# A graph network of four layers on one core: the third attention of the last layer by ordered edges, and no mask in the first aggregation

**Profile.** How to read it: one execution, slowest core, us unless ns; L and a number is a source line. 1 busy time by engine, 2 the same in 40 slices (tenths; PEclk the granted TensorE clock), 3 DMA queues, 4 the chain that set the end, 5 groups by cost and what they waited for, 6 DMA issues and landing times. The chain is left out here.

```text
span 11224.8 us, 120573 instructions
## 1 busy us (share of the span) xinstructions
PE 7045.3 (63%) x25982; PEld 4738.4 (42%) x25982; DVE 6051.5 (54%) x22165; ACT 2213.5 (20%) x7236; POOL 5190.0 (46%) x4764
## 2 busy tenths in 40 slices
PE   0455554773668679967976646689666366275538
PEld 0344443342566447645633324466444244123425
DVE  0566665996723241124435575441377577786633
ACT  0111110120100110011020010013277277243002
POOL 0788885373710450053007747400177276054746
PEclk9999999875587789678986666689877677697558
DMA  8222221130242465063056725400167367332237
GB/s 338 0 0 0 0 0 8 69 122 32 103 135 86 162 202 133 17 200 125 20 221 207 197 83 156 108 9 11 50 185 174 87 185 170 103 93 62 48 83 246
DMA packets 942026, 1188.28 MB, mean 106 GB/s; under 512 B 379296, under 2 KB 757754, under 8 KB 926641
## 3 DMA queue, kind: packets, MB, share of 16 engines
q0 software_dynamic: 313840, 482.96, 19.1%
q1 hardware_dynamic: 602214, 676.81, 18.5%
q10 hardware_dynamic: 25488, 23.21, 0.6%
HBM read 860.27 MB, written 322.23 MB: 105 GB/s over the span
## 5 line engine op out<-in xcount | busy, mean ns | idle before, releaser
L1991 POOL DMA_INDIRECT order_table<-order_records,order_place_place x672 | 660.0, 982 | 250.1 <-issue 217.0
L752 POOL DMA_INDIRECT edge_weights<-build_merged,build_cell x416 | 651.6, 1566 | 154.1 <-issue 137.0
L752 POOL DMA_INDIRECT edge_counts<-build_merged,build_cell x416 | 646.4, 1554 | 137.0 <-issue 104.2
L353 POOL IOTA f_gate_ranks<- 128x8 int32 (+2 forms) x4 | 0.6, 138 | 1321.4 <-POOLq L172 1311.7
L2432 PE MATMUL l_sums_acc<-l_sums_term,l_sums_hot 128*128 128x257 f32 x928 | 407.4, 590 | 205.1 <-issue 197.1
L2224 PE MATMUL l_scores_own_q<-l_scores_q_in,l_scores_hot 128*128 128x256 f32 x928 | 385.3, 569 | 214.4 <-DVE l_scores_hot L2238 102.0
L2420 POOL DMA_INDIRECT l_sums_v_in<-value_rows,l_source_rows x464 | 450.9, 972 | 145.4 <-issue 92.1
L2212 POOL DMA_INDIRECT l_scores_k_in<-key_rows,l_source_rows x464 | 447.1, 964 | 147.8 <-issue 128.0
L773 PE MATMUL build_keyrow<-identity,build_keycol 128*128 128x128 f32 x416 | 197.3, 474 | 492.1 <-DVE build_keycol L841 492.1
L2006 PE MATMUL order_place_found<-order_place_snap,order_place_low_turned 128*128 128x200 f32 (+1 forms) x1344 | 467.7, 441 | 0.0
L780 PE MATMUL build_sums<-build_addend,build_same 128*128 128x2 f32 x832 | 244.2, 363 | 354.5 <-DVE build_same L855 354.5
(11 more groups left out here) (875 smaller groups left out, 19517.3 us busy)
## 6 DMA issues: line engine op xcount, KB each, us to landing
order_place_rows<-order_key_rows SPq DMA_DIRECT2D x42, 2048.0 KB
edge_counts<-clear_fill SPq DMA_DIRECT2D x10, 4002.5 KB, 50.0
edge_weights<-clear_fill SPq DMA_DIRECT2D x10, 4002.5 KB, 91.5
l_sum_block_in<-edge_counts SPq DMA_DIRECT2D x25, 1600.0 KB
l_sum_block_in<-edge_weights SPq DMA_DIRECT2D x25, 1600.0 KB, 8.1
l_2s_count_in<-edge_counts SPq DMA_DIRECT2D x150, 256.0 KB, 2.6
order_part<-l_sums_total SPq DMA_DIRECT2D x232, 132.0 KB, 2.5
order_part<-l_0p_total SPq DMA_DIRECT2D x232, 132.0 KB
```

The costliest lines, as they stand in the source:

```text
L752: pool.indirect_dma_start(out=table, out_offset=bass.IndirectOffsetOnAxis(ap=cell[g][:, k, n:n + 1], axis=0), in_=merged[g][:, k, n:n + 1] ...
L1991: pool.indirect_dma_start(out=order.table, out_offset=bass.IndirectOffsetOnAxis(ap=place[:, c:c + 1], axis=0), in_=records[:, c, :], in_of ...
```

**Timings so far.**

| | us |
|---|---|
| median of 3 runs | 11262.31 (11258.99 to 11272.95) |
| the profiled execution, its own time | 11226.5 |
| its span in the profile | 11224.8 |
| PE busy | 7045.3 (63%) |
| DVE busy | 6051.5 (54%) |
| POOL busy | 5190.0 (46%) |
| ACT busy | 2213.5 (20%) |

**Reference program.**

```python
def gat_conv(x, W, att_src, att_dst, bias, src, dst, heads, out_ch, concat):
    xh = (x @ W).reshape(n, heads, out_ch)
    a_s = jnp.einsum('nhc,hc->nh', xh, att_src)
    a_d = jnp.einsum('nhc,hc->nh', xh, att_dst)
    e = a_s[src] + a_d[dst]
    e = jnp.where(e > 0, e, NEG_SLOPE * e)
    m = jax.ops.segment_max(e, dst, num_segments=n)
    e = jnp.exp(e - m[dst])
    denom = jax.ops.segment_sum(e, dst, num_segments=n)
    alpha = e / (denom[dst] + 1e-16)
    msg = xh[src] * alpha[:, :, None]
    out = jax.ops.segment_sum(msg, dst, num_segments=n)
    ...
    return out + bias
```

**Patch.** The third attention calls `attend_edges` with one head of width 256, with its own tables of rows (258 wide) and pieces in memory, over the same ordered edges as the first two; `add=True` makes the closing stage add the result to the residual. The mask, its transposes and its stores leave `aggregate`. The dense attention's functions are removed. The number of semaphores held before a clearing block is put between two stages falls from 100 to 55.

```diff
-    MOST = 100
+    MOST = 55
...
-def aggregate(nc, st, stage, table, src, finish, mask):
+def aggregate(nc, st, stage, table, src, finish):
...
-                    if mask is not None and t >= 2:
-                        store_mask(t - 2)
...
-                    for c, w in groups if mask is not None else ():
-                        if n >= 4:
-                            pe.wait_ge(compared, n - 3)
-                        for j in range(w):
-                            last = nc.tensor.transpose(turned[:, n % 4, j * P:(j + 1) * P], block_in[:, t % 3, c + j, :], st.ident[:, :])
-                        last.then_inc(transposed, 1)
-                        n += 1
...
-                    if mask is not None:
-                        mask_tile(t)
                     dve.wait_ge(multiplied, t + 1)
                     finish(nc, link, t, acc[:, t % 2, 0:D], extra).then_inc(finished, 1)
...
-def layer3_gnn(nc, st, d, order, table, mask):
+def layer3_gnn(nc, st, d, order):
...
             attend_edges(nc, st, f"l3_{n}", order, view, att, d[f"L3_gnn_W{n}"], d[f"L3_gnn_as{n}"], d[f"L3_gnn_ad{n}"], st.a, d[f"L3_gnn_b{n}"], room)
             elu_nodes(nc, st, f"l3_{n}elu")
             transpose_nodes(nc, st, f"l3_{n}turn", st.a)
-    att = Attention(st, 1, D)
-    attend(nc, st, "l3_2", att, table, mask, d["L3_gnn_W2"], d["L3_gnn_as2"], d["L3_gnn_ad2"],
-           Averaged(att, st.x, d["L3_gnn_b2"], add=True))
+        single_rows, single_pieces = dram("single_rows", (NP, D + 2)), dram("single_pieces", (NP, 3), BF16)
+        att = EdgeAttention(nc, st, 1, D, single_rows, single_pieces)
+        attend_edges(nc, st, "l3_2", order, view, att, d["L3_gnn_W2"], d["L3_gnn_as2"], d["L3_gnn_ad2"], st.x, d["L3_gnn_b2"], room, add=True)
...
-        layer0_gnn(nc, st, d, count_table, mask)
+        layer0_gnn(nc, st, d, count_table)
...
-        layer3_gnn(nc, st, d, order, count_table, mask)
+        layer3_gnn(nc, st, d, order)
```

More of the change, by code:

```diff
@@ L901, in _ @@
                     nc.scalar.activation(a[:, :], a[:, :], ACT.Sqrt).then_inc(rooted, 1)
-def aggregate(nc, st, stage, table, src, finish, mask):
+def aggregate(nc, st, stage, table, src, finish):
     by_block = lambda t: t[0:NP * NP, :].rearrange("(c p d) o -> p c (d o)", p=P, d=NP)
     view = by_block(table)
-    groups = [(c, min(4, TILES - c)) for c in range(0, TILES, 4)]
-    G = len(groups)
     with ExitStack() as ctx:
@@ L917, in aggregate @@
         multiplied, finished, chain = sem("multiplied"), sem("finished"), sem("chain")
[L918 to L922, removed]
         extra = finish.prepare(nc, ctx, stage) if hasattr(finish, "prepare") else None
@@ L929, in _ @@
                     finish.load(sp, extra)
-                def store_mask(t):
-                    sp.wait_ge(diagonal, t + 1)
-                    sp.dma_start(mask[t * P:(t + 1) * P, :], block_out[:, t % 2, :]).then_inc(stored[t % 2], 16)
                 for t in range(TILES):
@@ L938, in _ @@
                     sp.dma_start(block_in[:, t % 3, :, :], view[:, :, t * P:(t + 1) * P]).then_inc(loaded[t % 3], 16)
-                    if mask is not None and t >= 2:
-                        store_mask(t - 2)
-                if mask is not None:
[L942 to L945, removed]
             @block.tensor
             def _(pe):
-                n = 0
                 for t in range(TILES):
                     pe.wait_ge(loaded[t % 3], 16 * (t // 3 + 1))
-                    for c, w in groups if mask is not None else ():
-                        if n >= 4:
-                            pe.wait_ge(compared, n - 3)
-                        for j in range(w):
-                            last = nc.tensor.transpose(turned[:, n % 4, j * P:(j + 1) * P], block_in[:, t % 3, c + j, :], st.ident[:, :])
-                        last.then_inc(transposed, 1)
-                        n += 1
                     if t >= 2:
@@ L1064, in _, with layer0_gnn @@
                 nc.scalar.activation(length[:, :], length[:, :], ACT.Sqrt).then_inc(rooted, 1)
-def layer0_gnn(nc, st, d, count_table, mask):
+def layer0_gnn(nc, st, d, count_table):
     norm_nodes(nc, st, "l0_norm", st.x, st.a, False, scale=st.deg_out)
-    aggregate(nc, st, "l0_sum", count_table, st.a, scaled_into(st.b, st.deg_in), mask)
+    aggregate(nc, st, "l0_sum", count_table, st.a, scaled_into(st.b, st.deg_in))
     transpose_nodes(nc, st, "l0_turn", st.b)
@@ L1079, in layer1_gnn @@
     linear_nodes(nc, st, "l1_linear", d["L1_gnn_W"], None, D, scaled_into(st.b, st.deg_weight))
-    aggregate(nc, st, "l1_sum", weight_table, st.b, WeightedSum(st.a, st.b, st.deg_weight, d["L1_gnn_b"]), None)
+    aggregate(nc, st, "l1_sum", weight_table, st.b, WeightedSum(st.a, st.b, st.deg_weight, d["L1_gnn_b"]))
     transpose_nodes(nc, st, "l1_turn1", st.a)
@@ L1087 @@
 SLOPE = 0.2
[L1090 to L1103, removed]
@@ L1106, in attention_values @@
[L1106 to L1151, removed]
@@ L1154, in attention_maxima @@
[L1154 to L1173, removed]
-                        sp.wait_ge(reduced, (t - 2) * H)
-                    sp.dma_start(mask_in[:, t % 3, :], mask[t * P:(t + 1) * P, :]).then_inc(loaded[t % 3], 16)
-            @block.tensor
-            def _(pe):
-                n = 0
-                for h in range(H):
-                    for at, w in CHUNKS:
-                        if n >= 4:
-                            pe.wait_ge(copied, n - 3)
-                        for j in range(w // P):
-                            last = nc.tensor.transpose(turned[:, n % 4, j * P:(j + 1) * P],
-                                                       scores[:, at // P + j, 0, h:h + 1].to_broadcast([P, P]), st.ident[:, :])
-                        last.then_inc(transposed, 1)
-                        n += 1
-            @block.scalar
-            def _(act):
-                n = 0
-                for h in range(H):
-                    for at, w in CHUNKS:
-                        act.wait_ge(transposed, n + 1)
-                        nc.scalar.copy(row[h][:, at:at + w], turned[:, n % 4, 0:w]).then_inc(copied, 1)
-                        n += 1
-            @block.vector
-            def _(dve):
-                link = Chain(dve, chain)
-                dve.wait_ge(copied, H * len(CHUNKS))
-                n = 0
-                for t in range(TILES):
-                    dve.wait_ge(loaded[t % 3], 16 * (t // 3 + 1))
-                    for h in range(H):
-                        if n >= 1:
-                            dve.wait_ge(reduced, n)
-                        nc.vector.tensor_tensor_reduce(junk[:, :], row[h], mask_in[:, t % 3, :], 1.0, -3e38, ALU.add, ALU.max,
-                                                       top[:, t, h:h + 1]).then_inc(reduced, 1)
-                        n += 1
-                dve.wait_ge(reduced, n)
-                src, dst = scores[:, :, 0, :], scores[:, :, 1, :]
-                link(nc.vector.tensor_tensor(top[:, :, :], top[:, :, :], dst, ALU.add))
-                link(nc.vector.scalar_tensor_tensor(out=top[:, :, :], in0=top[:, :, :], scalar=SLOPE, in1=top[:, :, :], op0=ALU.mult, op1=ALU.max))
-                link(nc.vector.tensor_tensor(shifts[:, :, 0, :], dst, top[:, :, :], ALU.subtract))
-                link(nc.vector.scalar_tensor_tensor(out=shifts[:, :, 1, :], in0=dst, scalar=SLOPE, in1=top[:, :, :], op0=ALU.mult, op1=ALU.subtract))
-                link(nc.vector.tensor_scalar(dst, src, SLOPE, None, ALU.mult))
@@ L1224, in attention_sums @@
-def attention_sums(nc, st, stage, att, table, scores, shifts, finish):
-    H, G = att.heads, len(att.groups)
-    HU = min(H, 2)
-    U = H // HU
-    SLOTS = 6
-    DRAIN, TURN, SHIFT, LAG = 0, 1, 6, 3
-    NC = len(CHUNKS)
-    view = table[0:NP * NP, :].rearrange("(r d) o -> r (d o)", d=NP)
-    with ExitStack() as ctx:
-        sb, ps, sem = tools(nc, ctx, stage)
-        lent = st.aT[:, :, :].rearrange("p c n -> p (c n)")[:, 0:3 * H * CHUNK].rearrange("p (s h n) -> p s h n", s=3, h=H)
-        own_row = sb("row", [P, H, CHUNK])
-        rows = [[lent[:, q * 2 + k, :, :] if q * 2 + k < 3 else own_row[:, :, :] for k in range(2)] for q in range(2)]
-        count_in = sb("count_in", [P, 4, CHUNK])
-        e = sb("e", [P, SLOTS, 2, HU, CHUNK])
-        outT = sb("outT", [P, G, CHUNK])
-        alone = H == 1
-        total = sb("total", [P, 2, CHUNK]) if alone else None
-        acc = ps("acc", [P, 4, 512])
-        turned = ps("turned", [P, 2, 512])
-        final = ps("final", [P, 2, 512])
-        loaded = [sem(f"loaded{k}") for k in range(4)]
-        chain, transposed, copied, exped, maxed, weighed, summed, drained, final_ready, finished = (
-            sem(n) for n in ("chain", "transposed", "copied", "exped", "maxed", "weighed", "summed", "drained", "final_ready", "finished"))
-        totaled = sem("totaled")
-        extra = finish.prepare(nc, ctx, stage) if hasattr(finish, "prepare") else None
```

(181 more changed lines are left out.)

**Forecast.** GpSimd's gathers were taken to bound the new attention's pairs. Attention +168, mask -70 and clearing blocks +15 summed to 113 us slower: 11375 us, 11335 to 11420 in 8 of 10 cases.

**After the run.** Run time went up by 1.0%.

The kernel takes 11385.04 us (median of 4 runs, 11379.46 to 11388.31) against 11266.32 before (4 runs): ratio 1.0105, 95% interval 1.0088 to 1.0123, so 119 us slower (99 to 139). The profiled execution after took 11385.13 us, with a span of 11383.4. Stages are therefore compared by their own lengths.

A forecast was written before the change was run, and what follows sets the result against it.

The forecast's parts named there:

- The new attention takes about 773 us, bounded by GpSimd's gathers: Third attention: 773 us, 168 more than the dense one; its pairs go at GpSimd's gather rate, 2.59 us a pair.
- Dense attention: 605 us leave: Old third attention, from its first weight load at 9676.44 to the next stage at 10281.63: 605 us are removed.
- The mask's 625 transposes cost 70 us of TensorE: Layer 0's aggregation: TensorE bounds it, so without mask work it falls to layer 1's length, 70 us less.
- Ten more blocks that clear semaphores, 15 us: Between stages: clearing at 55 semaphores adds perhaps ten blocks, estimated at 1 to 2 us each, 15 us.
- The other side: Pairs: four heads' work makes the gather gap; one head gives 2.0 us a pair, kernel near 11220; faster-by-0.2% chance 0.04.
- 23 were forecast: Pairs of the new attention: 29 groups at 0.8 us less each than with four heads, 23 us.
- the five additions forecast at 8: Closing stage of the new attention: five additions on 128x1280 of 1.5 us each, about 8 us more.

**Why the prediction was right.**

The main cause: the attention over ordered edges takes 779.2 us where the dense one took 582.2, and the mask that is no longer made gives back 70.6. The kernel rose from 11266.3 to 11385.0 us, by 119; the forecast was 11375, 113 us slower. The direction held, and so did the bound that was named for the new attention. That the sum came within 10 us was partly luck: two of its terms were 23 and 15 us too large, and they entered with opposite signs.

- *The new attention takes about 773 us, bounded by GpSimd's gathers.* It took 779.2. Its middle stage, the pairs, walks 232 pairs of windows of 128 edges, and GpSimd gathers the source rows of each window. In 400 us of it GpSimd issued 310 gathers, one each 1.29 us (0.98 to 1.00 us, then 0.30 us to the next), as with four heads. With plain loads in their place the pairs fell from 656 to 580 us and the kernel to 11319.7 us (ratio to before 1.0037 instead of 1.0105); with gathers for the first 24 pairs alone they took 587 us and the kernel 11321.05 us (1.0040). Halving TensorE's sums while the gathers ran took 7 us off the pairs and nothing clear off the kernel (11387.72 us, 1.0098). So the bound is shown, and it is worth 69 to 77 us of the 197 by which the attentions differ.
- The rest of the 197 us lies elsewhere. The closing stage, which reads the sums back from memory and finishes every node, took 73.1 us and has no counterpart in the dense attention, and the stage that computes the values took 14.7 us more than the dense one's (47.7 against 33.0). And without their gathers the pairs still took 580 to 587 us, where the dense maxima and sums that they replace took 549 (97 and 452), so that the kernel stayed 44 to 48 us slower than the kernel before timed beside it. VectorE and TensorE are busy 0.81 and 0.73 of that time and wait for each other. Which link of that chain sets its pace was not settled: with plain loads, half of the sums left out took 7 us off the pairs and one VectorE operation a pair less took 12 us, but in both kernels VectorE waited on landing stores, and in the first TensorE's granted clock fell from 0.76 to 0.50.
- *Dense attention: 605 us leave.* This term was mis-sized: 582.2 us left. The stretch ran to the next load that SyncE issued, and the normalization behind the attention, which begins at 10258.94 and stays, lies inside it: 23 us too much.
- *The mask's 625 transposes cost 70 us of TensorE.* TensorE's busy time in the first aggregation went from 348 to 278 us and the stage from 358.6 to 288.0. With the mask made again and read by nothing, the kernel took 11460.66 us (ratio 1.0164 instead of 1.0105) and that aggregation 358.3 us.
- *Ten more blocks that clear semaphores, 15 us.* This term was mis-sized too: the trace has 6 such blocks before and 11 after, five more and not ten. The stages between the two that changed are 3.4 us shorter and those behind them 3.0 us longer, so no cost can be seen there. (One of the five lies ahead of the first aggregation, where the two profiles differ by 33 us in stages that it does not touch.) The error cancelled most of that in the dense term.
- *The other side: a gap between gathers that comes from the work of four heads.* The gap stayed at 0.30 us with one head, so that did not happen. Its price was a little high as well: from 2.59 to 2.0 us over 232 pairs is 137 us and not 150.

Small parts: against the second attention, the same code with four heads, the pairs were 20 us shorter (658.4 against 678.0, each up to the closing stage's first load), where 23 were forecast. The closing stage took 73.1 us against 66.5 there, for the five additions forecast at 8. From the store of the score pieces (the values' last store) to the first load of the pairs 13.9 us passed against 7.6 with four heads, which was not in the forecast. What the change alters there is the row of each node, 6 bytes instead of 24; whether that is why it takes longer was not tried.

The Trainium skill, "DMA: Bandwidth & Descriptors", section "SWDGE vs HWDGE vs iDMA", says that DMAs issued from GpSimd, direct and indirect, have their descriptors computed by software on that engine, while plain ones from SyncE have them made by hardware. The trace agrees in that the gather holds GpSimd itself, and for a time that the bytes don't change: 0.98 to 1.00 us for rows of 258 floats, and 0.975 us in a later attention of the kernel before, the one that scores the experts of layer 3, whose rows have 24.

**What to carry to other kernels.**

Before a dense stage is replaced by one over lists, find the fixed cost of one list step on the engine that can't be spared, here two indirect gathers of 1.29 us for every 256 edges, and multiply: 464 times 1.29 us was 599 us, more than the 582 us that the whole dense attention took. The stage itself took 656, as 58 us passed behind the last gather, and the stages around it, of values and of closing, came on top. Fewer heads, or half of TensorE's sums, did not lower that floor here. And when a stage is measured by the start of the next one's load, look for work of another stage that does no load and sits in between.

**What the runs showed of the hardware.**

When half of the large multiplications were left out of the pairs with the gathers in place, TensorE's granted clock fell from 0.68 of full speed to 0.50, the lower of its two levels (1.2 of 2.4 GHz) throughout, and the mean of one 128x258 multiplication rose from 559 to 702 ns. So with half the instructions TensorE was still busy 232 of 400 us, against 296. The same was seen with plain loads in place of the gathers: the clock fell from 0.76 to 0.50, the mean rose from 518 to 699 ns, and the busy time fell from 293 to 248 us. Part of what the lighter work saved was taken back by the clock.

The stages that build the dense tables and order the edges, the same in all kernels, ended 33 us sooner in the one profile of the kernel before than in that of the kernel after (the first aggregation began at 3168 us against 3200), and in the profiles of the other kernels it began at 3201 to 3209 us. The cause was not looked for. The profiled execution of the kernel before was 40 us below that kernel's median, a third of the effect that is looked for, so stages are better compared by their own lengths.
